# Where ScalarE's root, VectorE's second residual sum and the router's first pieces stand among the scan units of a selective-scan language-model tower

## The chip, the cores and the metric

The kernel runs on one core of one Trainium2 chip. The metric is the device time of one execution in microseconds (us). Engines are named TensorE (PE in the rows), VectorE (DVE), ScalarE (ACT), GpSimd (POOL) and SyncE (SP); each takes its instructions strictly in the order in which the program lists them, and waits on semaphores.

## What is computed

2048 tokens (2 sequences of 1024) with 128 features pass three stages.

```python
h = tok(x)                    # gather an embedding row, mask it by a gate, one of 5 expert matrices
h = h + attn(layernorm(h))    # two layers of a selective scan, then a decoder matrix
h = h + moe(layernorm(h))     # 8 experts, top 2 of them for each token, with a capacity
# one layer of attn, for the 16 states n of each of the 128 features d:
dt = softplus(h_in @ W_dt + b_dt)
a  = exp(dt * A[n]);  u = dt * h_in * B[n];  s[t] = a[t] * s[t-1] + u[t]
y  = sum over n of C[n] * s  +  D_skip * h_in
y  = layernorm(gelu(y) @ W_mix + b_mix) * g + b;   h_in = h_in + y
```

## The kernel before, in words

The middle stage is four phases p = 0 to 3: layer 0 with sequence 0 and 1, then layer 1 with sequence 0 and 1. Features lie on partitions and the 1024 tokens of a sequence along the free axis. A phase has 16 units n, one for each state:

- ScalarE makes the exponential a (line 664). That of unit n waits for the scan of unit n-4. Units 3, 6, 9 and 11 are "pooled": their exponential goes to the PSUM pair that u would use, and waits for the scan of unit n-2, so that of unit 9 waits for the scan of unit 7.
- TensorE spreads B over the partitions (a "spread", 96x512 bf16 matmuls). That of unit n waits for the scan of unit n-2. VectorE multiplies it by du (line 970). For pooled units GpSimd makes this product (line 472).
- VectorE runs the scan (line 983), GpSimd multiplies by C (line 466), and TensorE adds the product up in PSUM with an identity matrix, two units behind.

Between the units stand, at places that are written down by hand, the pieces that finish the phase before and prepare the next one. The lists name the unit behind whose exponential (ACT) or scan (DVE) a piece stands; for TensorE they name a pair of units k (units 2k and 2k+1) and 0 for early or 1 for late in it.

- Finishing phase p-1 inside phase p: `gelu`, TensorE's mix product, `centre`, TensorE's product with `mean_w` (the variance), `root` on ScalarE (lines 529 and 530: a logarithm and an exponential over 1024 columns, which gives 1/sqrt), then on VectorE `normed` (line 839) and `residual` (line 845, which makes the input of the next layer and releases TensorE's projection `project_bc` two phases on).
- Preparing phase p+1: `b_and_c` on ScalarE (lines 595 and 596), `first_rest` on VectorE (line 828, two operands in SBUF), and the softplus pieces that end in `step_size` (line 940).
- In the last phase the router's first round, for the 8 token tiles of sequence 0, is threaded in: `decoded` (VectorE, lines 852, 772 and 775), `deviation` (ScalarE, lines 529 and 530, small), `normalise` (VectorE, line 861: 8 small `tensor_scalar`, "the normalised rows"), TensorE's transposes of those rows (line 1179), `copy_z2T` (ScalarE, line 632) and TensorE's `logits`.

Behind the last scan VectorE runs `router(0)` (lines 876 to 933); line 927 gives the row numbers with which GpSimd scatters the rows (line 492, 32 indirect DMAs one after another), and the eight experts follow.

Of the kernel before, what the change touches and what calls it, by code (L numbers as in the profile page):

```python
# [41 lines left out]
def tower_kernel(nc, ids, emb_gate, tok_w, tok_b, A_log, W_B, b_B, W_C, b_C, W_dt, b_dt,  # L42
# [45 lines left out]
    with ctx:  # L88
# [192 lines left out]

        PE_POST = ((1, 1), (1, 1), (2, 1), (2, 1))
        PE_PREP = ((4, 0), (4, 0), (4, 1), (4, 1))
        ACT_POST = (5, 7, 9)
        ACT_PREP = (12, 14, 14)
        DVE_POST = (7, 7)
        DVE_PREP = (10, 12)
        POOL_PREP = (11, 12)
        PE_ROUTER = ((5, 1), (7, 1), (7, 1))
        ACT_ROUTER = (14, 14)  # L290
        DVE_ROUTER = (12, 12)

        def two_banks(p):

# [220 lines left out]
        def _(act):  # L515
# [107 lines left out]
            def deviation(g):  # L623
                js = slice(TPG * g, TPG * (g + 1))
                act.wait_ge(var2_ready, g + 1)
                reciprocal_root(rstd[:, 0, js], mv[:, js, 1], rstd[:, 1, js]).then_inc(rstd2_ready, 1)

            def copy_z2T(g):
                act.wait_ge(z2T_ready, g + 1)
                if g == NG // 2:  # L630
                    act.wait_ge(logits_ready, 1)
                v.activation(work[:, g % 2, 0:HALF], z2T_bank(g), ACT.Copy).then_inc(z2T_copied, 1)
# [12 lines left out]
            for p in range(NPH):  # L645
                act.wait_ge(dt_sum, p + 1)
                pieces = {}
                if p > 0:
                    for n, piece in zip(ACT_POST, (gelu, centre, root)):
                        pieces.setdefault(n, []).append(lambda piece=piece: piece(p - 1))  # L650
                if p + 1 == NPH:
                    pieces.setdefault(ACT_ROUTER[0], []).append(lambda: [deviation(g) for g in range(NG // 2)])
                    pieces.setdefault(ACT_ROUTER[1], []).append(lambda: [copy_z2T(g) for g in range(NG // 2)])
                if p + 1 < NPH:
# [41 lines left out]
        def _(dve):  # L696
# [151 lines left out]
            def decoded(g):  # L848
                js = slice(TPG * g, TPG * (g + 1))
                dve.wait_ge(dec_psum, g + 1)  # L850
                dve.wait_ge(bdec_added, 1)
                v.tensor_tensor(tok[:, js, :], decoded_bank(g).rearrange("p (q d) -> p q d", d=D), tok[:, js, :],
                                ALU.add).then_inc(tok_done, 1)
                dve.wait_ge(tok_done, g + 1)
                moments(g).then_inc(var2_ready, 1)

            def normalise(g):
                dve.wait_ge(rstd2_ready, g + 1)
                dve.wait_ge(g_ready, H_RING + NS * (NPH - 1) + 7)
                for j in range(TPG * g, TPG * (g + 1)):  # L860
                    last = v.tensor_scalar(z2[:, j, 0:D], tok[:, j, :], mv[:, j, 0:1], rstd[:, 0, j:j + 1],
                                           ALU.subtract, ALU.mult)
                last.then_inc(z2_ready, 1)
# [90 lines left out]
            for p in range(NPH):  # L954
                dve.wait_ge(dt_ready, p + 1)
                pieces = {}
                if p > 0:
                    for n, piece in zip(DVE_POST, (normed, residual)):
                        pieces.setdefault(n, []).append(lambda piece=piece: piece(p - 1))
                if p + 1 == NPH:  # L960
                    pieces.setdefault(DVE_ROUTER[0], []).append(lambda: [decoded(g) for g in range(NG // 2)])
                    pieces.setdefault(DVE_ROUTER[1], []).append(lambda: [normalise(g) for g in range(NG // 2)])
                if p + 1 < NPH:
# [83 lines left out]
        def _(pe):  # L1047
# [168 lines left out]
            for p in range(NPH):  # L1216
                early, late = {}, {}

                def put(slots, piece_list):
                    for (k, when), piece in zip(slots, piece_list):  # L1220
                        (early if when == 0 else late).setdefault(k, []).append(piece)
# [4 lines left out]
                if p + 1 == NPH:  # L1226
                    put(PE_ROUTER, [lambda piece=piece: piece(0) for piece in (decode, transpose_z2, logits)])
                if p + 1 < NPH:
# [121 lines left out]
```

## Time and profile before

| what | value |
|---|---|
| time, median of 3 runs | 478.1 us (477.69 to 480.4) |
| the profiled execution | 477.55 us, its span 475.8 us |
| busy: PE, DVE, ACT, POOL | 317.5, 326.6, 181.0, 313.1 us |
| first scan of phase 0, 1, 2, 3 starts at | 72.7, 126.4, 185.9, 245.0 us |
| last scan starts at | 309.75 us |
| first scatter (line 492) starts at | 323.76 us |

No engine is busy for more than 69% of the span, so the busy shares alone don't say what sets the time. What the 1.75 us between span and time hold lies outside the instructions. Each row of a timeline reads: start, duration, engine, line, operation, output<-input with partitions x elements, how often, and in brackets how long the engine had been idle and who released it. Rows of TensorE's weight loads are left out.

### The profile page before, as it was taken

To read this page: it belongs to the slowest core of one execution; us is meant where nothing else is said; L and a number is where in the kernel's file an instruction comes from. 1 tells how busy PE (TensorE), PEld (TensorE's weight loads), DVE (VectorE), ACT (ScalarE), POOL (GpSimd) and SP (SyncE) were. 2 spreads that over 40 slices of the span, in tenths; PEclk is the share of its full clock that TensorE was granted. 3 is DMA by queue.
4 is the path that set the end of the run, shared out by engine and by line. 5 is a ranking of instruction groups with operands and counts; after the bars stand their busy time and mean duration, and the time that the engine had idled before them with its cause. 6 is when DMAs were issued, how large, how long until landed. Compare 5 with 4: busy or idle time off the path is not lost.

```text
span 475.8 us, 4129 instructions
## 1 busy us (share of the span) xinstructions
PE 317.5 (67%) x1136; PEld 173.0 (36%) x1136; DVE 326.6 (69%) x601; ACT 181.0 (38%) x238; POOL 313.1 (66%) x210
## 2 busy tenths in 40 slices
PE   0299543887887678876798765975400899999900
PEld 0155221332333233332333323423300688878700
DVE  6678759899996899969999699489660122131115
ACT  1124584258076380764717630143110322333202
POOL 6769506899899687996979964326775045554432
PEclk9999975999899799997889969787555799999975
DMA  3403659908961089510895100021111133433035
GB/s 94 106 11 140 263 184 319 371 24 241 378 216 54 10 265 350 214 55 11 265 371 198 50 0 0 0 90 34 56 39 52 32 118 97 137 104 97 17 104 166
DMA packets 42616, 63.45 MB, mean 133 GB/s; under 512 B 7858, under 2 KB 17643, under 8 KB 42342
## 3 DMA queue, kind: packets, MB, share of 16 engines
q1 hardware_dynamic: 39782, 58.68, 37.5%
q0 software_dynamic: 2816, 4.57, 3.3%
q8 instruction: 7, 0.11, 0.1%
q14 instruction: 11, 0.09, 0.1%
HBM read 53.39 MB, written 11.08 MB: 136 GB/s over the span
## 4 chain that ended last, share of the span: by engine, by line
DVE 38%; PE 29%; issue 14%; DMA 7%; ACT 5%; POOL 4%; SPq 1%; DVEq 0%; POOLq 0%; ACTq 0%
PE ps L1051 27%; DVE h_ring L983 19%; DVE ps L970 5%; DMA big<-in_W 3%; POOL x_rows L492 2%; DVE tok L789 1%; DMA a_ring<-y_tok 1%; DVE ps L839 1%; DVE h_ring L1038 1%; ACT ps L664 1%; POOL g_ring L466 1%; POOL big L421 1%; DVE dt L940 1%; DVE stats L772 1%; DMA big<-in_emb_gate,idx 1%
## 5 line engine op out<-in xcount | busy, mean ns | idle before, releaser
L466 POOL TENSOR_TENSOR g_ring<-h_ring,big 128x1024 f32<-128x1024 f32 x64 | 150.9, 2373 | 61.6 <-issue 33.9
L1051 PE MATMUL ps<-g_ring,ident 128*128 128x512 f32 x256 | 134.0, 654 | 0.9 <-POOL g_ring L466 0.9
L983 DVE TENSOR_TENSOR_SCAN h_ring<-a_ring,ps 128x1024 f32<-128x1024 f32 x48 | 108.3, 2275 | 8.0 <-issue 7.6
L1051 PE MATMUL ps<-split,sel 96*128 96x512 bf16 (+1 forms) x128 | 43.3, 404 | 59.9 <-DVE h_ring L983 57.3
L1051 PE MATMUL ps<-big 128*128 128x128 f32 (+1 forms) x448 | 75.6, 327 | 3.4 <-ACT big L685 1.0
L504 POOL DMA_INDIRECT y_tok<-big,dest_i x40 | 38.8, 971 | 53.3 <-DVE big L1021 42.7
L1051 PEld LDWEIGHTS ps<-g_ring,ident 128*128 128x128 f32 x256 | 53.6, 210 | 55.4 <-issue 45.6
L1051 PEld LDWEIGHTS ps<-big 128*128 128x128 f32 x448 | 59.9, 194 | 16.6 <-issue 5.6
L970 DVE TENSOR_TENSOR ps<-du,ps 128x1024 f32<-128x1024 f32 x48 | 57.4, 1215 | 5.0 <-PE ps L1051 4.8
L664 ACT ACTIVATE a_ring<-dt,negA 128x1024 f32<-128x1024 f32 x48 | 53.6, 1138 | 15.0 <-DVE h_ring L983 13.4
L685 ACT ACTIVATE big<-ps,b_sb 128x640 f32<-128x640 f32 x32 | 25.4, 794 | 74.7 <-PE ps L1051 74.7
L664 ACT ACTIVATE ps<-dt,negA 128x1024 f32<-128x1024 f32 x16 | 17.9, 1118 | 86.0 <-DVE h_ring L983 86.0
L1051 PEld LDWEIGHTS ps<-split,sel 96*128 96x128 bf16 x128 | 10.6, 103 | 101.0 <-DVE h_ring L983 83.8
L492 POOL DMA_INDIRECT x_rows<-big,into x32 | 31.3, 977 | 19.0 <-DVE into L927 9.9
L1021 DVE TENSOR_TENSOR big<-ps,b_bc 128x256 f32<-128x256 f32 (+1 forms) x16 | 7.9, 491 | 44.5 <-PE ps L1051 44.5
L472 POOL TENSOR_TENSOR big<-big,du 128x1024 f32<-128x1024 f32 x16 | 37.7, 2354 | 0.0
L983 DVE TENSOR_TENSOR_SCAN h_ring<-ps,big 128x1024 f32<-128x1024 f32 x16 | 36.3, 2271 | 0.0
L1051 PE MATMUL ps<-tokw,big 128*128 128x512 f32 (+1 forms) x64 | 23.2, 471 | 0.0
L421 POOL DMA_INDIRECT big<-in_emb_gate,idx x16 | 15.5, 969 | 6.6 <-issue 4.4
L1270 PE MATMUL ps<-ident,big 128*128 128x128 f32 x40 | 6.3, 292 | 20.3 <-DMA big<-x_rows 20.3
L1003 DVE COPY big<-ps 128x640 f32<-128x640 f32 x7 | 5.8, 825 | 18.8 <-PE ps L1270 18.8
L789 DVE SCALAR_TENSOR_TENSOR tok<-ps,oh,tok 128x128 f32<-128x128 f32 x64 | 17.2, 340 | 1.1 <-ACT tok L558 1.1
(172 smaller groups left out, 353.4 us busy)
## 6 DMA issues: line engine op xcount, KB each, us to landing
big<-c_dram SPq DMA_DIRECT2D x64, 512.0 KB, 8.2
big<-b_dram SPq DMA_DIRECT2D x32, 256.0 KB, 8.8
big<-in_W SPq DMA_DIRECT2D x16, 256.0 KB, 3.3
x_rows<-big SPq DMA_DIRECT2D x1, 2600.0 KB, 9.6
big<-x_rows SPq DMA_DIRECT2D x8, 325.0 KB, 3.1
y_tok<-big SPq DMA_DIRECT2D x1, 2048.0 KB, 14.0
a_ring<-y_tok SPq DMA_DIRECT2D x8, 256.0 KB, 4.7
out<-h_ring SPq DMA_DIRECT2D x4, 256.0 KB, 2.5
```

The source lines that it names most:

```text
L421: v.indirect_dma_start(emb[:, j, :], None, emb_gate, bass.IndirectOffsetOnAxis(ap=idx[:, j:j + 1], axis=0)).then_inc(emb_in[h], 16)
L466: v.tensor_tensor(g_ring[:, n % GU, :], h_ring[:, n % GU, :], big[:, u % CR, :], ALU.mult)\
L472: v.tensor_tensor(pool_u[k], pool_u[k], du[:, p % 2, :], ALU.mult).then_inc(pool_u_ready, 1)
L492: v.indirect_dma_start(x_rows, bass.IndirectOffsetOnAxis(ap=into[:, k, j:j + 1], axis=0), z2[:, j, :], None, bounds_check=ROWS - 1, oob_is ...
L504: v.indirect_dma_start(y_tok, bass.IndirectOffsetOnAxis(ap=dest_i[e % 2][:, t:t + 1], axis=0), ob[e % 2][:, t, :], None, bounds_check=TOPK ...
L664: v.activation(a_, dt[:, p % 2, :], ACT.Exp, scale=negA[:, p // NSEQ, n:n + 1]).then_inc(a_ready, 1)
L685: v.activation(hid[i][:, f, :].rearrange("p (a b) -> p a b", a=2), bank(2 * (f % 2), 2).rearrange("p (a b) -> p a b", a=2)[:, :, 0:CAP // ...
L789: ins = v.scalar_tensor_tensor(tok[:, j, :], y, oh[:, j, e:e + 1], tok[:, j, :], ALU.mult, ALU.add)
L970: v.tensor_tensor(bank(2 * (n % 2), 2), du[:, p % 2, :], bank(2 * (n % 2), 2), ALU.mult)\
L983: v.tensor_tensor_scan(h_ring[:, n % GU, :], a_, u_, 0.0, ALU.mult, ALU.add).then_inc(scanned, 1)
L1021: v.tensor_tensor(ob[i][:, t0:t1, :], part_psum(a), b2_bc[:, bass.ds(e, 1), :].broadcast_to([P, t1 - t0, D]), ALU.add)\
L1051: return v.matmul(out_ap, lhsT, rhs, start=start, stop=stop)
```

## The change

Nine numbers in the lists of places change; no instruction is added, removed or resized.

```diff
-        ACT_POST = (5, 7, 9)
+        ACT_POST = (5, 7, 8)
-        DVE_POST = (7, 7)
+        DVE_POST = (7, 8)
-        PE_ROUTER = ((5, 1), (7, 1), (7, 1))
-        ACT_ROUTER = (14, 14)
-        DVE_ROUTER = (12, 12)
+        PE_ROUTER = ((5, 1), (7, 0), (7, 1))
+        ACT_ROUTER = (15, 15)
+        DVE_ROUTER = (12, 13)
```

In phases 1, 2 and 3 `root` stands ahead of the exponential of unit 9 instead of behind it, and `residual` behind the scan of unit 8 instead of behind that of unit 7, where `normed` stays. In phase 3 `deviation` and `copy_z2T` stand behind the exponential of unit 15 instead of 14, `normalise` behind the scan of unit 13 instead of 12, and the transposes of the rows between the two halves of the addition of unit 12 instead of behind the addition of unit 13.

## Rows read from the trace of the kernel before

**Rows 1.** The page's chain that ended last, by engine.

```profile
DVE 38%; PE 29%; issue 14%; DMA 7%; ACT 5%; POOL 4%; SPq 1%; DVEq 0%; POOLq 0%; ACTq 0%
```

**Rows 2.** Waits: total us, times, longest us.

```profile
DVE ps L839 <- ACT ps L530: 9.9, 3, 3.3
...
DVE h_ring L983 <- issue: 7.6, 1, 7.6
```

**Rows 3.** Timeline of VectorE in phase 1: scan 7 to first_rest.

```profile
147.14 2.26 DVE L983 TENSOR_TENSOR_SCAN h_ring<-a_ring,ps 128x1024 f32<-128x1024 f32 x1
152.69 1.29 DVE L839 SCALAR_TENSOR_TENSOR ps<-ps,cols,work 128x1024 f32<-128x1024 f32 x1 [3.29 <-ACT ps L530]
154.02 1.28 DVE L845 SCALAR_TENSOR_TENSOR hT<-ps,cols,hT 128x1024 f32<-128x1024 f32 x1
...
156.47 2.29 DVE L983 TENSOR_TENSOR_SCAN h_ring<-a_ring,ps 128x1024 f32<-128x1024 f32 x1
...
165.58 0.83 DVE L828 TENSOR_TENSOR rest<-bc,split 96x512 f32<-96x512 f32 x1 [1.19 <-ACT split L596]
```

**Rows 4.** Timeline of ScalarE in the same stretch.

```profile
149.50 1.12 ACT L664 ACTIVATE ps<-dt,negA 128x1024 f32<-128x1024 f32 x1 [3.25 <-DVE h_ring L983]
150.55 1.07 ACT L529 ACTIVATE ps<-ps,eps_col 128x1024 f32<-128x1024 f32 x1
...
164.29 0.69 ACT L595 ACTIVATE bc<-ps,bbc 128x512 f32<-128x512 f32 x1 [1.06 <-PE ps L1051]
164.87 0.67 ACT L596 ACTIVATE split<-ps,bbc 96x512 bf16<-96x512 f32 x1
```

**Rows 5.** Timeline of TensorE in the same stretch.

```profile
146.18 1.88 PE L1051 MATMUL ps<-work,mean_w 128*128 128x512 f32 x4
147.89 0.60 PE L1051 MATMUL ps<-split,sel 96*128 96x512 bf16 x2
...
158.82 1.04 PE L1051 MATMUL ps<-split,sel 96*128 96x512 bf16 x2 [6.89 <-DVE h_ring L983]
```

**Rows 6.** Timeline of GpSimd in the same stretch.

```profile
158.89 2.34 POOL L466 TENSOR_TENSOR g_ring<-h_ring,big 128x1024 f32<-128x1024 f32 x1 [4.58 <-issue]
...
163.50 7.55 POOL L466 TENSOR_TENSOR g_ring<-h_ring,big 128x1024 f32<-128x1024 f32 x3
```

**Rows 7.** Timeline in phase 2: product of unit 8, and first_rest.

```profile
218.41 2.34 POOL L466 TENSOR_TENSOR g_ring<-h_ring,big 128x1024 f32<-128x1024 f32 x1 [4.58 <-issue]
...
224.35 1.57 DVE L828 TENSOR_TENSOR rest<-bc,split 96x512 f32<-96x512 f32 x1 [0.45 <-ACT split L596]
```

**Rows 8.** Timeline of VectorE at the end of phase 3.

```profile
293.28 2.11 DVE L861 TENSOR_SCALAR big<-tok,mv,rstd 128x128 f32<-128x128 f32 x8
295.31 2.28 DVE L983 TENSOR_TENSOR_SCAN h_ring<-a_ring,ps 128x1024 f32<-128x1024 f32 x1
...
309.75 2.29 DVE L983 TENSOR_TENSOR_SCAN h_ring<-a_ring,ps 128x1024 f32<-128x1024 f32 x1 [7.61 <-issue]
...
312.44 2.10 DVE L879 TENSOR_TENSOR lg<-lg,rmax 128x64 f32<-128x64 f32 x1
```

**Rows 9.** Timeline of TensorE and GpSimd at the end of phase 3.

```profile
297.65 1.03 PE L1051 MATMUL ps<-split,sel 96*128 96x512 bf16 x2 [6.14 <-DVE h_ring L983]
...
308.19 1.95 PE L1051 MATMUL ps<-wr,work 128*128 128x8 f32 x16 [0.25 <-ACT work L632]
...
312.11 2.34 POOL L466 TENSOR_TENSOR g_ring<-h_ring,big 128x1024 f32<-128x1024 f32 x1 [7.50 <-DVE h_ring L983]
```

**Rows 10.** Timeline in router(1): a small VectorE instruction beside a scatter.

```profile
339.26 0.97 POOL L492 DMA_INDIRECT x_rows<-big,into  x1 [0.30 <-issue]
...
339.83 0.40 DVE L900 TENSOR_SCALAR rmax<-rmax 128x4 f32<-128x4 f32 x1
```

**Rows 11.** Line 879 in its three executions: ns min/median/max.

```profile
L879 DVE TENSOR_TENSOR lg<-lg,rmax x3: 191/192/2096, 312.4 to 345.6; 128x32 f32<-128x32 f32 x2, 128x64 f32<-128x64 f32 x1
```

**Rows 12.** Windows, the experts: us, busy by engine, granted clock, DMA.

```profile
375.00:457.00 82.00, 74.74 (x478) 61.52 (x476) 17.65 (x47) 24.61 (x31) 38.70 (x40) 1.00 0.28 84
```

## The prediction

> **What bounds the kernel now.** I read the page's chain first: VectorE and TensorE alternate on it [rows 1], so neither busy share alone sets the time, and the stretches have to be read one at a time. Then the waits, for stalls of VectorE inside the four phases, because a phase is as long as VectorE's own list plus its stalls (scans start one behind the other with no gap elsewhere). Two stand out: VectorE waits three times, 9.9 us in all, for ScalarE's root, and once 7.6 us ahead of a scan [rows 2]. The timelines of VectorE, then of whoever releases it, show why.
>
> In phase 1 the scan of unit 7 ends at 149.40 and `normed` starts only at 152.69 [rows 3]. The exponential of unit 9 may start only when scan 7 has ended (149.50), and root's first half stands behind it, at 150.55 [rows 4]. So `normed`, which follows scan 7 on VectorE, waits for an exponential that waited for the same scan. What root really needs, TensorE's variance product, had ended at 148.06 [rows 5].
>
> At the end of phase 3 the last scan idles 7.61 us [rows 8]. The profile names no releaser; by the code it is its exponential, which stands behind `copy_z2T`, which needs the transposes, which stand on TensorE behind the addition of unit 13. After this scan `router(0)` starts, and GpSimd's scatters and the experts follow it, so an earlier end of the phases moves everything behind them as a block.
>
> **Root ahead of exponential 9.** Root can start when the variance is there, 148.06, plus 0.04: 148.10. From its start to `normed` took 152.69 - 150.55 = 2.14 [rows 3, 4], so `normed` starts at 150.24 instead of 152.69: 2.45 us less, 0.84 of the idle time stays. Exponential 9 now starts at about 150.2 and takes 1.12; its scan comes two steps later (`normed` 1.29, a product, scan 8 2.29), so it is covered by some 5 us. Root blocks ScalarE only in a stretch where it sat idle for 3.25 [rows 4]. Waits 3.3 long three times [rows 2] mean the same saving in phases 1, 2 and 3: 7.35 us.
>
> **Second residual sum behind scan 8.** Same 1.28 us, one unit on, so VectorE's own sum is unchanged. What was queued behind it, scan 8, gets its end 2.45 + 1.28 = 3.73 earlier (155.03), and with it TensorE's spread of unit 10. TensorE's projection waits for the residual, now at 156.3; TensorE would come to it at 156.0 to 156.9, so this wait costs about nothing. In phase 1 `b_and_c` waited 1.06 for that projection and `first_rest` 1.19 for `b_and_c` [rows 3, 4]. From the spread (158.82) to the second half's end (165.54) took 6.7; from 155.1 that gives 161.8. ScalarE has by then done exponentials 11 and 12, whose scans moved by 2.45, and comes out at 161.9; `first_rest` can start at 161.95, with scan 10 just done. Its wait of 1.19 goes.
>
> How long `first_rest` itself takes depends on GpSimd. It has both operands in SBUF; in phase 1 it took 0.83, in phase 2 1.57 [rows 3, 7]. In phase 1 a product of GpSimd ended at about 165.83 (163.50 plus a third of the row, the first of three [rows 6]) and `first_rest` at 166.41: it gets going when that product is over. Product 9 of GpSimd will end at 155.16 + 6.94 = 162.1, and `first_rest`, already waiting, ends at 162.7, against 166.41: 3.7 in all in phase 1 (2.45 + 1.19 + 0.1). In phase 2 the same sums, from 218.41 [rows 7], put its end at 222.2 instead of 225.92: 3.7 again (2.45 + 0.45 idle + 0.8 shorter). If GpSimd's next product gets in first, `first_rest` is held for another 2.35 in that phase. I take no such loss, since in both rows the waiting VectorE went first, and keep 2.35 for each phase in the range. Phase 3 has no `first_rest`: 2.45. Below nothing these terms can't go: nothing is added to any engine. Sum of the phases: 3.7 + 3.7 + 2.45 = 9.85.
>
> **Router pieces behind the last exponential.** Exponential 15 needs only scan 11 in its new place, so it is done long before its scan, and the 7.61 in front of scan 15 goes. `deviation` had its data from `decoded` at 291.5 and later, when ScalarE was idle, so it loses nothing by its new place.
>
> **Normalised rows one unit on.** The 8 instructions (2.11 [rows 8]) move behind scan 13. There they meet GpSimd's product 13, which starts at the end of that scan; before, GpSimd was idle beside them. The trace shows what such a meeting costs: line 879 took 0.19 twice and 2.10 once [rows 11], the once beside a GpSimd product that ended at 314.45, and line 879 ended 0.09 later [rows 8, 9]. That one has two SBUF operands. For a `tensor_scalar` with one, line 900 took 0.40 and ended at 340.23, just where the scatter beside it ended [rows 10]. So I take the rows as held for one product, 2.3 us; bounds 0 (VectorE starts first and keeps going) and 2.35.
>
> The Trainium skill ("SBUF — State Buffer", section "SBUF: two separate sides") says that VectorE and GpSimd share one port pair as an exclusive lock, taken for a whole instruction by a VectorE instruction with two SBUF inputs or in a two-port mode. By that rule the rows are held for product 13; without it the sum would be that of the rival "no hold". The trace agrees for two SBUF inputs: line 879's 2.10 against 0.19.
>
> By this, scan 15 ends at 312.04 - 7.61 + 2.3 = 306.7, GpSimd's product 15 at 306.7 + 2.4 = 309.15, and line 879 behind it at 309.25 instead of 314.54: 5.3 us less.
>
> **Transposes early.** This decides whether `router(0)` has its logits. TensorE started at the end of scan 13 (297.65) and finished the logits at 310.14 [rows 9]: 12.5 us, with part of it at the lower clock (its pair of spreads took 1.03 against 0.60 [rows 5]). Scan 13 now ends 2.1 earlier, since the rows stand behind it: logits at about 307.9 with the same clock, and 0.5 us later `router(0)` reaches line 879, at 308.4, before 309.25. So TensorE isn't last, with 0.85 us to spare. The transposes themselves wait for the rows until about 300; at the lower clock TensorE has additions until then. The second halves of the additions behind the transposes only feed the last `gelu`, which needs GpSimd's product 15 anyway.
>
> **Sum.** 9.85 + 5.3 = 15.15. 477.55 - 15.15 = 462.4 for an execution like the profiled one. The median shown is 0.55 above it: 462.9, say 463.
>
> **The rivals.**
>
> *No hold, and TensorE at the full clock.* The rows keep ahead of product 13 and scan 15 ends at 304.4. Then product 15 ends at 306.9 and line 879 at 307.0, if the logits are there by 306.3, for which TensorE must lose the low-clock part (the two spreads alone save 0.4; twelve more passes were slow). Gain 7.5 at the end: 460.7. With the lower clock and no hold, the logits at 307.9 are last and the time is 462.3, inside my forecast. Against it: rows 10 and 11, and that TensorE still idles 4.1 us ahead of this stretch, where 6.14 and 6.89 went with the lower clock [rows 5, 9].
>
> *GpSimd first.* `first_rest` comes within 0.15 us of GpSimd's boundary in phases 1 and 2. If GpSimd wins once: 465.3; twice: 467.6.
>
> *Root still late.* If the variance comes late (TensorE at its lower clock in that stretch, which makes four passes of 0.43 into 0.86 and the additions ahead of them longer), `normed` waits as before. For: the phases shift against the clock's changes. Against: the three waits before are equal. The 7.35 goes and about 1.5 of the rest: 471.8.
>
> *The moves do nothing.* VectorE's list stays as long and another wait takes each stall's place, GpSimd's above all. GpSimd is busy for about 51 of a phase's 59 us, idle 4.58 ahead of product 8 [rows 6]; a phase of 55.5 still holds that. 478.
>
> *Slower.* Everything from the first scatter on keeps its shape only while TensorE has its full clock in the experts, 1.00 from 375 to 457, where it is busy 74.7 of 82 us [rows 12]. If the earlier start brings the lower level there, each us at it loses nearly half. It decides from some 35 us on: 35 x 0.91 / 2 = 16 eats the gain of 15.15, and 40 us, which cost 18.2, give 463 + 18.2 = 481.2. Nothing in the trace points to it but the lower level in other stretches.
>
> **How the numbers follow.** Forecast (461 to 465) 0.62; no hold with the full clock 0.10; GpSimd first once or twice 0.13; root still late 0.07; nothing 0.04; slower 0.04. The range takes the first three and their bounds, 460 to 467.6: 0.85, the rest lies outside. 0.5% (2.4 us) is about what a measurement of this kernel can tell from no change. Faster: 0.62 + 0.10 + 0.13 + 0.07 = 0.92; same 0.04; slower 0.04.
>
> **What would show it.** Right: the idle ahead of line 839 about 0.8 three times, no idle ahead of line 828; scan 15 directly behind scan 14; line 861's eight at about 4.4 us instead of 2.11; first scatter at about 308.6 (323.76 - 15.15); the distance from it to the end unchanged, 152 us. Wrong: line 839 still waiting about 3 us; line 828 above 2.5 us; line 876 idling for TensorE; a granted clock below 1.00 in the experts.

## The result, and the profile after

| | before | changed |
|---|---|---|
| median of 4 runs | 479.12 us (477.69 to 480.4) | 465.03 us (464.5 to 466.06) |
| profiled execution, span | 477.55, 475.8 us | 465.11, 463.4 us |
| ratio to before | | 0.9701, 95% interval 0.9674 to 0.9727 |

Faster by 3%, 14.1 us by the medians, inside the range of 460 to 467.6; the predicted gain was 15.15. The two profiled executions lie only 12.4 us apart, because the one of before is 1.6 us faster than its median. The sums by stage below are of profiled executions.

First the waits of the changed kernel that answer to [rows 2]. The 7.6 us ahead of a scan is gone from the list, and line 839 shows in VectorE's timeline with 0.86 where it had 3.29. Phase 1 from scan 7 to `first_rest`, as [rows 3]:

```profile
148.66 2.26 DVE L983 TENSOR_TENSOR_SCAN h_ring<-a_ring,ps 128x1024 f32<-128x1024 f32 x1
151.78 1.29 DVE L839 SCALAR_TENSOR_TENSOR ps<-ps,cols,work 128x1024 f32<-128x1024 f32 x1 [0.86 <-ACT ps L530]
152.98 1.22 DVE L970 TENSOR_TENSOR ps<-du,ps 128x1024 f32<-128x1024 f32 x1
154.23 2.29 DVE L983 TENSOR_TENSOR_SCAN h_ring<-a_ring,ps 128x1024 f32<-128x1024 f32 x1
156.43 1.26 DVE L845 SCALAR_TENSOR_TENSOR hT<-ps,cols,hT 128x1024 f32<-128x1024 f32 x1
...
163.35 0.83 DVE L828 TENSOR_TENSOR rest<-bc,split 96x512 f32<-96x512 f32 x1
```

The times stand 1.52 later than before, because phase 1 began that much later. From the end of scan 7 (150.92) to `normed` are 0.86 us instead of 3.29, and line 828 has no idle time. ScalarE in the same stretch, as [rows 4]:

```profile
149.61 1.09 ACT L529 ACTIVATE ps<-ps,eps_col 128x1024 f32<-128x1024 f32 x1 [1.85 <-PE ps L1051]
150.73 1.01 ACT L530 ACTIVATE ps<-ps 128x1024 f32<-128x1024 f32 x1
151.65 1.11 ACT L664 ACTIVATE ps<-dt,negA 128x1024 f32<-128x1024 f32 x1
```

Root now waits for TensorE's variance alone, and exponential 9 follows it; its scan starts at 157.61.

The end of phase 3 on VectorE, as [rows 8], then TensorE and GpSimd, as [rows 9]:

```profile
284.33 2.25 DVE L983 TENSOR_TENSOR_SCAN h_ring<-a_ring,ps 128x1024 f32<-128x1024 f32 x1
286.50 4.14 DVE L861 TENSOR_SCALAR big<-tok,mv,rstd 128x128 f32<-128x128 f32 x8
290.56 2.34 DVE L970 TENSOR_TENSOR ps<-du,ps 128x1024 f32<-128x1024 f32 x2
292.82 4.45 DVE L983 TENSOR_TENSOR_SCAN h_ring<-a_ring,ps 128x1024 f32<-128x1024 f32 x2
298.18 0.22 DVE L876 TENSOR_TENSOR lg<-ps,br_bc 128x64 f32<-128x64 f32 x1 [0.91 <-PE ps L1051]
...
298.69 1.26 DVE L879 TENSOR_TENSOR lg<-lg,rmax 128x64 f32<-128x64 f32 x1
```

```profile
286.64 1.03 PE L1051 MATMUL ps<-split,sel 96*128 96x512 bf16 x2 [4.15 <-DVE h_ring L983]
...
296.30 1.85 PE L1051 MATMUL ps<-wr,work 128*128 128x8 f32 x16
```

```profile
286.66 2.36 POOL L466 TENSOR_TENSOR g_ring<-h_ring,big 128x1024 f32<-128x1024 f32 x1 [3.56 <-DVE h_ring L983]
295.23 4.65 POOL L466 TENSOR_TENSOR g_ring<-h_ring,big 128x1024 f32<-128x1024 f32 x2 [6.21 <-DVE h_ring L983]
```

The last two scans are one piece (one row, x2). The rows of line 861 took 4.14 instead of 2.11, beside GpSimd's product 13, which started at 286.66. Taken one by one, the first of the eight started ahead of that product, the second alone took 2.37 and ended with it (289.11 against 289.02), and the other six took 0.33 each as before. By the view of this line (ns min/median/max, the second round's eight included):

```profile
L861 DVE TENSOR_SCALAR big<-tok,mv,rstd x16: 317/334/2366, 286.5 to 318.9; 128x128 f32<-128x128 f32 x16
```

TensorE finished the logits at 298.15, 0.91 after VectorE wanted them. Line 879 ended at 299.95, 0.07 after GpSimd's product 15.

The profiles of all kernels below, cut at rows that each of them has (the first scan of a phase, the first and last scatter), in us:

| kernel | to the first scan | phase 0 | phase 1 | phase 2 | phase 3 to first scatter | scatters | last scatter to end | span |
|---|---|---|---|---|---|---|---|---|
| before | 72.7 | 53.7 | 59.5 | 59.0 | 78.8 | 40.2 | 111.8 | 475.8 |
| changed | 74.1 | 53.9 | 55.3 | 55.4 | 70.6 | 40.6 | 113.6 | 463.4 |
| changed again (c1) | 73.4 | 53.5 | 55.3 | 55.4 | 70.6 | 40.8 | 114.1 | 463.2 |
| root only (e1) | 73.7 | 53.7 | 56.5 | 58.8 | 75.8 | 40.2 | 111.4 | 470.1 |
| residual only (e2) | 72.7 | 53.4 | 60.2 | 58.1 | 78.7 | 40.3 | 112.0 | 475.4 |
| router only (e3) | 72.8 | 53.5 | 59.4 | 59.0 | 73.2 | 40.8 | 113.1 | 471.8 |
| normed at unit 8 (e4) | 72.7 | 53.2 | 54.5 | 54.5 | 71.4 | 40.6 | 113.5 | 460.5 |
| rows at unit 12 (e5) | 74.2 | 53.9 | 55.3 | 55.4 | 72.3 | 39.7 | 114.0 | 464.7 |
| ScalarE at unit 14 (e6) | 73.8 | 53.7 | 55.3 | 55.4 | 70.6 | 40.6 | 113.8 | 463.3 |
| transposes late (e7) | 73.4 | 53.5 | 55.3 | 55.4 | 70.6 | 40.8 | 112.7 | 461.8 |
| scan 6 first (e8) | 72.7 | 54.2 | 56.5 | 56.4 | 70.8 | 40.6 | 113.5 | 464.7 |
| both old places (e9) | 72.8 | 53.6 | 55.3 | 55.4 | 73.0 | 40.2 | 111.3 | 461.7 |
| GpSimd yields (e10) | 72.9 | 53.3 | 55.3 | 55.4 | 68.9 | 39.7 | 112.2 | 457.8 |
| all three (e11) | 73.5 | 54.1 | 56.5 | 56.4 | 69.8 | 39.7 | 113.4 | 463.5 |

The phases and the stretch to the first scatter repeat to 0.1 us. Up to the first scan the same instructions took 72.7 to 74.2, and differences there are put down to the run: the changed kernel itself had 74.1 and 73.4.

### The profile page after: what moved, and what is told of

The parts are those of the page before. It is cut to its first block, busy times and chain, and to the rows that moved or that the text cites. A ratio compares the mean times of both kernels' runs of the same rounds, so it can differ in the third digit from the quotient of the medians.

```text
span 463.4 us, 4129 instructions
## 1 busy us (share of the span) xinstructions
PE 314.6 (68%) x1136; PEld 172.3 (37%) x1136; DVE 325.8 (70%) x601; ACT 181.2 (39%) x238; POOL 313.0 (68%) x210
## 4 chain that ended last, share of the span: by engine, by line
PE 34%; DVE 31%; issue 14%; ACT 9%; DMA 7%; POOL 4%; SPq 1%; DVEq 0%; POOLq 0%; ACTq 0%
PE ps L1051 32%; DVE h_ring L983 15%; DVE ps L970 4%; DMA big<-in_W 3%; POOL x_rows L492 2%; ACT a_ring L664 2%; DVE tok L789 1%; DMA a_ring<-y_tok 1%; DVE h_ring L1038 1%; DVE stats L772 1%; POOL big L421 1%; ACT ps L529 1%; ACT ps L530 1%; DVE hT L845 1%; DMA big<-in_emb_gate,idx 1%
## 5 line engine op out<-in xcount | busy, mean ns | idle before, releaser
L1051 PE MATMUL ps<-g_ring,ident 128*128 128x512 f32 x256 | 127.3, 626 | 0.0
L1051 PE MATMUL ps<-big 128*128 128x128 f32 (+1 forms) x448 | 76.6, 329 | 3.8 <-DMA big<-in_W 1.4
L1051 PE MATMUL ps<-split,sel 96*128 96x512 bf16 (+1 forms) x128 | 41.9, 392 | 50.8 <-DVE h_ring L983 48.8
L1051 PEld LDWEIGHTS ps<-g_ring,ident 128*128 128x128 f32 x256 | 51.6, 202 | 50.6 <-issue 42.3
L664 ACT ACTIVATE a_ring<-dt,negA 128x1024 f32<-128x1024 f32 x48 | 53.6, 1138 | 15.1 <-DVE h_ring L983 14.2
L664 ACT ACTIVATE ps<-dt,negA 128x1024 f32<-128x1024 f32 x16 | 17.9, 1117 | 72.7 <-DVE h_ring L983 72.7
```

Of the source, the lines that this page charges most:

```text
L664: v.activation(a_, dt[:, p % 2, :], ACT.Exp, scale=negA[:, p // NSEQ, n:n + 1]).then_inc(a_ready, 1)
L1051: return v.matmul(out_ap, lhsT, rhs, start=start, stop=stop)
```

## The experiments

### Each part alone

The diff changes six numbers, not the nine named above, in three parts.

```diff
# e1: root only
-        ACT_POST = (5, 7, 9)
+        ACT_POST = (5, 7, 8)
# e2: residual only
-        DVE_POST = (7, 7)
+        DVE_POST = (7, 8)
# e3: router only
+        PE_ROUTER = ((5, 1), (7, 0), (7, 1))
+        ACT_ROUTER = (15, 15)
+        DVE_ROUTER = (12, 13)
```

> The kernel before with root alone moved ahead of exponential 9; residual stays directly behind normed. My theory (root waited for an exponential that it does not need): the idle ahead of line 839 falls from 3.29 to 0.86 in each of phases 1 to 3, 7.3 us in all. Scan 8 ends only 2.45 earlier, so TensorE's projection and b_and_c come only as much earlier, the idle of 1.19 and 0.45 ahead of line 828 stays, and the total gain is 7.3 us: 471.8 where before is 479.1, ratio 0.985. Rival (the phases are bound by GpSimd or TensorE and the wait moves elsewhere): idle of VectorE appears at another line and the ratio is 0.993 or more.

> The kernel before with residual alone moved behind scan 8; root stays behind exponential 9. My theory (residual behind scan 8 lets scan 8 end 1.28 earlier, and through TensorE's spread and projection takes away b_and_c's wait): the 3.29 ahead of line 839 stays, the idle of 1.19 and 0.45 ahead of line 828 goes to near 0, gain 1.5 to 2.4 us, ratio 0.995 to 0.997. Rival (projection now waits for the later residual): idle ahead of line 828 unchanged or longer, ratio 1.000 or more.

> The kernel before with only the router's three lists changed. My theory: phases 1 and 2 as before; the 7.61 ahead of the last scan goes, line 861's eight take about 4.1 instead of 2.1 beside GpSimd's product 13, gain at the end 5.3 to 6 us, ratio 0.988. Rival (parts overlap, so that the router part gains more alone): 7.6 or more, ratio 0.984. If this part and the two before add up to the whole, the sum of the three gains is 15 to 16 us without what differs by run in the stage ahead and the experts.

Before was 478.07 us in this group. Root only: 472.34, ratio 0.9867 (0.9828 to 0.9907). Residual only: 477.54, 0.9987 (0.9971 to 1.0004), which can't be told from no change. Router only: 473.44, 0.9899 (0.9868 to 0.9929). The gains, 5.7, 0.5 and 4.6 us by the medians, add up to 10.8, and the whole has 14 to 15: some 3 to 4 us belong to the parts together.

The stages show which. Root only gives 3.0 in phase 1 and 0.3 in phase 2, where I had put 2.45 in each, though `normed` waits 0.85 in both. VectorE in phase 2 of that kernel, then GpSimd:

```profile
217.21 2.29 DVE L983 TENSOR_TENSOR_SCAN h_ring<-a_ring,ps 128x1024 f32<-128x1024 f32 x1
220.96 2.87 DVE L828 TENSOR_TENSOR rest<-bc,split 96x512 f32<-96x512 f32 x1 [1.47 <-ACT split L596]
```

```profile
218.61 4.66 POOL L466 TENSOR_TENSOR g_ring<-h_ring,big 128x1024 f32<-128x1024 f32 x2
```

`first_rest` idled 1.47 for ScalarE's pieces and became ready at 220.96, just as GpSimd went from product 9 into product 10 (half of the piece behind 218.61: 220.94). It ended only 0.56 after product 10 had, at 223.83: 2.87 us. It came so late because TensorE's projection, for which ScalarE's pieces wait, took 3.17 us at a granted clock of 0.59, where it took 2.16 at 0.86 in the kernel before. Residual only misses a boundary too, in phase 1, by 0.3 us:

```profile
164.51 2.63 DVE L828 TENSOR_TENSOR rest<-bc,split 96x512 f32<-96x512 f32 x1 [0.53 <-ACT split L596]
```

So phase 1 of e2 is longer than before, 60.2, and phase 2 shorter, 58.1. My theory for e2 held in its mechanism (the idle ahead of line 828 went from 1.19 and 0.45 to 0.53 and 0) and not in its price, because the rival "GpSimd first" took the gain back. Together, root and residual bring `first_rest` ahead of GpSimd's boundary in both phases: 55.3 and 55.4. The router part alone gives 5.6 up to the first scatter, as expected.

### The three places of the router part

```diff
# e5: rows back behind scan 12
-        DVE_ROUTER = (12, 13)
+        DVE_ROUTER = (12, 12)
# e6: ScalarE's pieces back
-        ACT_ROUTER = (15, 15)
+        ACT_ROUTER = (14, 14)
# e7: transposes back
-        PE_ROUTER = ((5, 1), (7, 0), (7, 1))
+        PE_ROUTER = ((5, 1), (7, 1), (7, 1))
# e9: e6 and e7 together
```

> The changed kernel itself once more, as the control for this group. My theory: phases 1 and 2 last 55.3 us, the stretch from the first scan of phase 3 to the first scatter 70.6; what differs from the first profile lies ahead of the first scan and behind the first scatter. Rival (the 1.4 us later first scan and the 2.2 us longer tail belong to the change): the first scan starts at 74.1 again and the tail is again 154.2.

> The changed kernel with normalise back behind scan 12, ahead of GpSimd's product 13. My theory (the hold by GpSimd makes line 861 4.14 instead of 2.11, but TensorE's logits are last): line 861 takes 2.11, scan 15 ends 2 us earlier, but scan 13 ends 2.1 later and TensorE with it, so line 876 starts about 2 us later, idle ahead of it 5 us, line 879 no longer held, and the first scatter comes 0.9 us later. Rival (the hold is on the path): first scatter 2 us earlier.

> The changed kernel with ScalarE's two router pieces back behind exponential 14. My theory (with the transposes early, copy_z2T ends at about 294.6, and exponential 15 behind it 1.1 later, so the last scan waits 0.6 only, and line 876 waits for TensorE until 298.2 anyway): idle 0.6 ahead of the last scan, first scatter 0 to 0.7 us later. Rival (this place is what removed the 7.6): last scan idle for several us, time up by 5.

> The changed kernel with the transposes back behind the additions of units 12 and 13, everything else as changed. My theory (the last scan is freed by ScalarE's place, so the transposes' place is worth only the copy that then no longer overlaps additions): last scan at once, line 876 idle about 1.5 instead of 0.9, first scatter 0.3 to 0.9 us later. Rival (the early slot is what brings the gain): 3 us or more later.

> The changed kernel with ScalarE's router pieces back behind exponential 14 and the transposes back behind the additions, so only root, residual and the rows (unit 13) are as changed. Each of the two alone cost nothing. My theory (either place alone frees the last scan, and only both old places together bring the wait back): copy_z2T ends near 296, exponential 15 at 297, the last scan idles about 3, first scatter 2.5 to 3 us later than changed, ratio 0.973 to 0.975. Rival (the rows' place behind scan 13 alone removed the wait): no idle ahead of the last scan.

Against a before of 478.65 us: c1 463.69, ratio 0.9678 (0.9647 to 0.9709); e5 464.40, 0.9686 (0.9654 to 0.9719); e6 464.69, 0.9694 (0.9659 to 0.973); e7 464.04, 0.9693 (0.9667 to 0.9718). e9, against 479.86: 465.11, 0.9702 (0.9671 to 0.9734). No time tells one of them from the other; the profiles do. In c1 the first scan came 0.7 earlier than in the first profile of the changed kernel, so that part varies by run; the stretch from the first scatter to the end was long again, 154.9, so that part belongs to the change, as the rival of c1 had it.

Either place alone is enough, as long as the rows stand behind scan 13; with the rows behind scan 12 neither was tried alone. With ScalarE's pieces back (e6) the first scatter comes as early as in the changed kernel, to 0.1 us, and with the transposes back (e7) too. Only both together bring the wait back. ScalarE and VectorE in e9:

```profile
293.92 1.08 ACT L632 ACTIVATE work<-ps 128x512 f32<-128x512 f32 x2 [10.44 <-PE ps L1179]
294.89 1.15 ACT L664 ACTIVATE a_ring<-dt,negA 128x1024 f32<-128x1024 f32 x1
```

```profile
284.99 4.15 DVE L861 TENSOR_SCALAR big<-tok,mv,rstd 128x128 f32<-128x128 f32 x8
...
296.12 2.29 DVE L983 TENSOR_TENSOR_SCAN h_ring<-a_ring,ps 128x1024 f32<-128x1024 f32 x1 [2.53 <-issue]
```

The last exponential runs behind `copy_z2T`, the last scan behind it, and the first scatter comes 2.4 later than in the changed kernel. In the kernel before ScalarE had the same order, with the exponential over at 309.66 and the scan at 309.75:

```profile
307.54 1.08 ACT L632 ACTIVATE work<-ps 128x512 f32<-128x512 f32 x2 [13.61 <-PE ps L1179]
308.51 1.15 ACT L664 ACTIVATE a_ring<-dt,negA 128x1024 f32<-128x1024 f32 x1
```

This confirms who released the 7.61 of [rows 2], which no row names. Only 2.53 of it comes back in e9, because the rows now stand between scan 13 and the last scan: they alone fill 4.15 us of the wait. TensorE's transposes came 8.2 us behind scan 13 instead of 9.3, which is about the rest. The time doesn't show the 2.4: in this run the scatters and what follows took 151.6 where c1 took 154.9.

With the rows behind scan 12 (e5) they take 2.11 again, and VectorE is done 2 us earlier and then waits for TensorE:

```profile
284.50 2.11 DVE L861 TENSOR_SCALAR big<-tok,mv,rstd 128x128 f32<-128x128 f32 x8
...
291.07 4.46 DVE L983 TENSOR_TENSOR_SCAN h_ring<-a_ring,ps 128x1024 f32<-128x1024 f32 x2
301.05 0.23 DVE L876 TENSOR_TENSOR lg<-ps,br_bc 128x64 f32<-128x64 f32 x1 [5.53 <-PE ps L1051]
```

The first scatter is 1.7 later (0.9 expected), and against c1 1.1 of that comes back in the scatters: the 17th follows as closely as the others here (0.3 us), where it comes 1.4 us behind the 16th in c1. So the new place of the rows pays by giving TensorE scan 13 earlier, and its price, the hold, was hidden in part.

### The hold by itself

```diff
# e10, in GpSimd's product(n)
                     pool.wait_ge(y_added, u + 1)
+                    if p + 1 == NPH and n == 13:
+                        pool.wait_ge(z2_ready, NG // 2)
```

> The changed kernel with one wait added: in the last phase GpSimd's product 13 waits until line 861's eight are done. My theory (line 861 is held because product 13 runs beside it): line 861 takes 2.1 instead of 4.14, scan 15 ends 2 us earlier, line 876 still waits for TensorE, product 15 ends 2 us earlier so that line 879 takes 0.2, and the first scatter comes 1.0 us earlier at most (0.3 where TensorE is later). Rival (line 861 is slow for another reason, as where its operands lie): it stays above 4 and the first scatter comes 0 to 2 us later.

460.64 us against 479.86, ratio 0.9607 (0.9576 to 0.9638): 3.4 us under c1 by ratio (0.9678 - 0.9607, of 479) and the lowest of all, though the interval of e4 below (0.96 to 0.9641) overlaps it. VectorE in e10, whose lines from 466 on are two further (863 for 861, 878 for 876, 881 for 879), then GpSimd:

```profile
284.87 2.11 DVE L863 TENSOR_SCALAR big<-tok,mv,rstd 128x128 f32<-128x128 f32 x8
286.90 2.35 DVE L972 TENSOR_TENSOR ps<-du,ps 128x1024 f32<-128x1024 f32 x2
...
295.92 0.23 DVE L878 TENSOR_TENSOR lg<-ps,br_bc 128x64 f32<-128x64 f32 x1 [2.30 <-PE ps L1053]
296.18 0.22 DVE L880 TENSOR_REDUCE rmax<-lg 128x8 f32<-128x64 f32 x1
296.43 0.23 DVE L881 TENSOR_TENSOR lg<-lg,rmax 128x64 f32<-128x64 f32 x1
```

```profile
287.15 2.35 POOL L468 TENSOR_TENSOR g_ring<-h_ring,big 128x1024 f32<-128x1024 f32 x1 [5.68 <-PE ps L1053]
291.57 4.64 POOL L468 TENSOR_TENSOR g_ring<-h_ring,big 128x1024 f32<-128x1024 f32 x2 [2.07 <-issue]
```

With product 13 out of the way the same eight instructions take 2.11. And product 15 is over before the router's third instruction, which takes 0.23 instead of 1.26. So GpSimd's product beside them is what made both slow, and the rival (another reason, such as where the operands lie) is out. The Trainium skill ("SBUF — State Buffer", section "SBUF: two separate sides") has it as an exclusive lock on a port pair that VectorE and GpSimd share, taken by a VectorE instruction with two SBUF inputs or in a two-port mode. That agrees with line 879, which has two SBUF inputs; that line 861, with one, runs in a two-port mode is not shown by any row.

The gain, 1.7 up to the first scatter, is more than the 1.0 I allowed. I had read 1.0 from the first profile of the changed kernel, where TensorE finished the logits 11.6 us behind scan 13 at a granted clock of 0.63 in the first 6.4 us of that stretch. In e10 they took 10.9, at 0.70 in the first 5.6, and in c1 the same; there line 879 took 1.91, so that 1.7 was to be had. Another 1.1 comes in the scatters, whose second round is no longer late.

### Two further moves in the phases

```diff
# e4: normed one unit on too
-        DVE_POST = (7, 8)
+        DVE_POST = (8, 8)
# e8: e4, and where the first unit of a pair is pooled (unit 6 alone), VectorE's order is
#     scan 6, product 7, scan 7  instead of  product 7, scan 6, scan 7
# e11: e8 and e10
```

> The changed kernel with normed moved one unit on too, so that normed and residual both stand behind scan 8. The changed kernel still idles 0.86 ahead of line 839 three times. My theory (root is done by then, and scan 8 does not need normed): that idle goes, scan 8 ends 2.15 earlier, nothing new waits, gain 2.6 us more than the changed kernel: 462.4 where that is 465.0, ratio to before 0.965. Rival (the projection waits for the residual, which now starts 1.3 later behind scan 8, and b_and_c and first_rest behind it): idle of about 1 ahead of line 828 in phases 1 and 2, gain 0.9 or less.

> The kernel with normed at unit 8, and in each phase the scan of the pooled unit 6 ahead of the product of unit 7 on VectorE instead of behind it. My theory (VectorE idles 0.70 four times because TensorE's spread of unit 7 waits for scan 5 and the product behind it is next in line; scan 6 needs neither): the idle ahead of line 970 goes in all four phases, 2.8 us less than with normed at unit 8 alone: 458 where that was 460.7, ratio 0.956 to 0.958. Rival (scan 6 then waits for GpSimd's own product of unit 6, which ends only 0.3 ahead): new idle ahead of line 983, gain 1 or less.

> All three together: normed at unit 8, scan 6 ahead of product 7, GpSimd's product 13 behind the rows. If the gains add up: 465.0 - 2.6 - 2.8 - 0.3 to 1.0, which is 458 to 459, ratio 0.954 to 0.957. Rival (TensorE becomes the last in the phases, as its decoder products already made VectorE idle 1.06 with normed at unit 8): 460.5 or more.

e4: 460.73 against 478.07, ratio 0.9621 (0.96 to 0.9641). The idle ahead of line 839 is gone and phases 1 and 2 last 54.5, 0.8 and 0.9 less, as expected. In phase 3 VectorE idles 1.06 for the decoder's product (line 852) and 0.38 ahead of line 970, and the stretch is 0.8 longer. So of the 2.7 us under c1 (0.9678 - 0.9621, of 479), which is what I had forecast (2.6), phases 1 to 3 explain only 0.9. The rest lies mostly ahead of the first scan and behind the last scatter, and isn't shown to come from the edit: that the number came out is luck.

e8 is a miss: 466.34 against 479.86, ratio 0.9726 (0.9692 to 0.9759), 5 us slower than e4. The idle of 0.70 ahead of line 970 is gone from all phases, as I wrote, and scan 6 waits for nothing. But phases 1 and 2 last 56.5 and 56.4, and phase 0 is 1.0 longer than in e4. VectorE and GpSimd in phase 1:

```profile
160.81 3.75 DVE L828 TENSOR_TENSOR rest<-bc,split 96x512 f32<-96x512 f32 x1
164.49 2.27 DVE L988 TENSOR_TENSOR_SCAN h_ring<-ps,big 128x1024 f32<-128x1024 f32 x1
```

```profile
159.34 4.68 POOL L466 TENSOR_TENSOR g_ring<-h_ring,big 128x1024 f32<-128x1024 f32 x2
```

`first_rest` came at 160.81, in the middle of product 9, and this time was held through product 10 as well, to 164.0. In phase 0 it took 2.33 instead of 1.01. Neither of my theories for e8 had that; it is the rival "GpSimd first" of the prediction, at a price of 2.9 in each of phases 1 and 2. e11 shows the same 56.5 and 56.4 and, against e8, 1.0 up to the first scatter and 0.9 in the scatters from e10's wait: 465.23, ratio 0.9703 (0.9676 to 0.9731).

What decides at such a boundary is open. `first_rest` went first after waiting about 0.3 (before and changed, phase 1), 0.8 (e1, phase 1) and 1.0 us (before, phase 2), and lost after waiting 0.9 (e8, both phases). So the length of its wait doesn't decide it. The row of e1:

```profile
163.60 1.41 DVE L828 TENSOR_TENSOR rest<-bc,split 96x512 f32<-96x512 f32 x1 [0.63 <-ACT split L596]
```

Nor was e4 tried together with e10.

## Why the prediction was right

- **Root ahead of exponential 9.** Idle left 0.84 predicted, 0.86 measured, in all three phases.
- **Residual, b_and_c, first_rest.** 3.7 predicted for phases 1 and 2 each; 4.2 and 3.7 measured. Phase 1 had 0.40 more from a wait of VectorE for TensorE's spread of unit 12, which the sum left out and which also went (row below). The 165.83 for the end of GpSimd's product is not the third of [rows 6], which gives 166.0, but the product did end at 165.86. The price of first_rest's meeting with GpSimd, called a rival with 2.35 a phase, was shown in e1, e2 and e8: 1.8 to 2.9.
- **Router pieces and rows.** The hold was put at 2.3 and was 2.0. Line 879 was to wait for GpSimd and did: it lasted from 298.69 to 299.95, 1.26 us, where I had 0.85 (308.4 to 309.25), and 0.23 of each is its own time. One of my signs of being wrong did show: line 876 idled 0.91 for TensorE, and it cost nothing only because line 879 behind it was held for longer. The 12.5 us from scan 13 to the logits were 11.6: the lower clock ended earlier (granted 0.50 in the first 5.4 us before, 0.63 in the first 6.4 changed), and `copy_z2T` now ran beside the additions; of the fourteen additions in that row of before some five were slow, not "twelve more passes". Phase 3 up to the first scatter: 7.75 predicted (2.45 + 5.3), 8.2 measured. That exponential 15's new place frees the last scan was only half of it: with the rows behind scan 13 the transposes' new place would have done it too (e6, e7, e9). And the evidence for the hold was thinner than I made it: line 900 took 0.40 beside one scatter of the kernel before and 0.17 beside another (at 348.91), and the 0.19 of line 879 was of 128x32, where 128x64 takes 0.23 alone (e5, e10). It was e10 that showed it.
- **What was mis-sized.** The sum for what the edits touch came out as 16.1 (4.2 + 3.7 + 8.2) against 15.15, 1.0 too small. The step that failed is the last term, "the distance from the first scatter to the end unchanged, 152 us": it was 154.2, and 154.9 in c1. 0.4 to 0.6 of it is the 17th scatter, which waits for the router's second round. The rest lies behind the last scatter, 1.8 to 2.3. These two errors go against each other, and that the total came as near as 14.1 to 15.15 owes something to that: the median of 465.03 lies at the very edge of the forecast's 461 to 465.

The row of the wait for the spread of unit 12, of the kernel before:

```profile
169.01 2.52 DVE L970 TENSOR_TENSOR ps<-du,ps 128x1024 f32<-128x1024 f32 x2 [0.40 <-PE ps L1051]
```

For the rest behind the last scatter, the windows of 13 us from it on, of before and of changed (us, busy of each engine, granted clock, DMA share, GB/s), show where 1.0 of the 1.8 goes:

```profile
364.00:377.00 13.00, 6.89 (x22) 4.80 (x23) 0.82 (x1) 1.76 (x3) 0.97 (x1) 0.58 0.20 57
```

```profile
349.80:362.80 13.00, 6.73 (x15) 4.46 (x16) 0.82 (x1) 1.41 (x2) 0.95 (x1) 0.50 0.21 57
```

Both kernels start the first expert at the lower clock (0.50 granted). Before is back at the higher one 11.0 us behind the last scatter, the changed kernel only after 13.3 (12.6 in c1), with 15 matmuls in the window where before had 22: the first expert's row transposes and the second's lie 8.4 us apart instead of 7.3, and 8.0 in c1. The waits of TensorE for the experts' weights are a little longer as well:

```profile
PE ps L1051 <- DMA big<-in_W: 0.9, 3, 0.4
```

```profile
PE ps L1051 <- DMA big<-in_W: 1.4, 4, 0.6
```

The first is before, the second changed (total us, times, longest), from 349 to 460 us of each. That is the direction of the rival "slower", at a small price: from 363.1 to 442 us the changed kernel's granted clock is 1.00 again. Before, e1, e2 and e9, the four in which the last scan waits, have 111.3 to 112.0 from the last scatter to the end, the others 112.2 to 114.1; why the clock comes back later in those was not settled. A further 1.4 of the profiled execution lies ahead of the first scan and varies by run.

## What to carry to other kernels

A piece that is threaded into another engine's queue should stand where its own inputs are ready, and not behind an instruction that waits for the very one it is to follow; the neighbour's wait is what it inherits. Before moving a VectorE instruction with SBUF operands, look at what GpSimd runs beside its new place, since a meeting cost 2.0 us here, most of a GpSimd product, and 2.9 in e8, more than a whole one; one wait that lets the short instructions go first can be worth more than the move. Where two edits shift the same boundary, measure them together: each alone can land on the wrong side of it.

## What the runs showed that I had not expected

- A VectorE subtraction of 96x512 took 0.79 (e4) to 3.75 us (e8) by where in GpSimd's sequence it became ready; 3.75 is the rest of one product, all of the next and 0.55 of its own, so a VectorE instruction that waits does not always go at the next boundary (e8).
- An added wait on GpSimd made the kernel faster, 460.64 us, with the time of the eight rows going from 4.14 to 2.11 (e10).
- Of the eight rows only one was held, from its start to the end of GpSimd's product (2.37 us); the other seven took their usual 0.32 to 0.34.
